# Rotary attention: one transpose for the probabilities, 32x32 value products, shared PSUM banks

### Which function is being tuned?

```python
def _L1_attn_ref(x, qkv_w, qkv_b, proj_w, proj_b):      # x is the layer norm of h
    ...
    B, S, H = x.shape
    qkv = (x @ qkv_w.T + qkv_b).reshape(B, S, 3, NUM_HEADS, HEAD_DIM)    # 12 heads of 16
    q, k, v = (qkv[:, :, 0], qkv[:, :, 1], qkv[:, :, 2])
    q = _rope(q).transpose(0, 2, 1, 3)
    k = _rope(k).transpose(0, 2, 1, 3)
    v = v.transpose(0, 2, 1, 3)
    scores = jnp.einsum('bhqd,bhkd->bhqk', q, k) / math.sqrt(HEAD_DIM)
    weights = jax.nn.softmax(scores, axis=-1)
    context = jnp.einsum('bhqk,bhkd->bhqd', weights, v)
    context = context.transpose(0, 2, 1, 3).reshape(B, S, H)
    return context @ proj_w.T + proj_b

h = h + _L1_attn_ref(_layernorm(h, axis=-1), ...)
```

### What does the change do?

The probabilities are turned by one transpose of 128x384, which leaves each sequence's 32x32 blocks at its own 32 rows. The values become 48 products of 32x32 for a tile in place of 12 of 128x128: two heads share a 32-column strip, the even head's values in its first 16 columns and the odd head's in its last 16, the rest being zero, and the two products of a strip accumulate. The four sequences go to banks 4 to 7. ScalarE fetches the result in two copies in place of one, and the projection has two products of 128 rows in place of three, with a constant row of ones in their input that carries its bias. To free banks 5 to 7, the projection goes to bank 2, which holds the values, and the two transposes and the values of the next part all go to bank 0; new waits order these uses. The stages are put into another order on TensorE and on VectorE: the projection and its addition come first.

```diff
-    TURN_BANK, VALUES_BANK = 5, 7
+    TURN_BANK, VALUES_BANK = 0, 0
     def ones(self, sp):
...
         QK, QKT = sb("qk", [P, 2 * HEADS, HP]), sb("qk_t", [P, 2, 2 * HEADS, HP])
-        PB = sb("probs_blocks", [P, 2, HEADS, P])
+        PT = sb("probs_turned", [P, 2, HEADS, 32])
         V, SC = sb("v", [P, 5, HEADS, HP]), sb("scores", [P, 3, HEADS, 32])
         top, total = sb("top", [P, HEADS]), sb("total", [P, 2, HEADS])
-        OT = sb("o_t", [P, 2, 3, P])
+        OT = sb("o_t", [P, 2, 2, P])
         norm = GroupNorm(k, "a")
...
         heads = lambda x: x.rearrange("p (h d) -> p h d", d=16)
+        own_half = lambda x: x.rearrange("p (g four) d -> p g (four d)", four=2).rearrange("p g (n d) -> p g n d", d=16)[:, :, 0:4:3, :]
         with nc.Block() as block:
...
             def _(sp):
...
                         pe.wait_ge(xt_ready.sem, xt_ready.after(t))
+                    if t >= 14:
+                        pe.wait_ge(then.vg_kept.sem, then.vg_kept.after(t - 13))
                     for c in range(NC):
...
                     last.then_inc(x_turned.sem, 1)
+                def turn_next(t):
+                    pe.wait_ge(xt_ready.sem, xt_ready.after(min(t + 13, T)))
+                    if t >= 2:
+                        pe.wait_ge(then.vg_kept.sem, then.vg_kept.after(t - 1))
+                    then.turn(pe, t)
+                def values_next(t):
+                    pe.wait_ge(then.xt_ready.sem, then.xt_ready.after(min(t + 2, T)))
+                    then.values(pe, t)
                 def qkv(t):
...
                         pe.wait_ge(v_ready.sem, v_ready.after(t))
+                    if t >= 5:
+                        pe.wait_ge(added.sem, added.after(t - 4))
                     for dst, cols in ((ps[:, 1, 0:2 * D], slice(0, 2 * D)), (ps[:, 2, 0:D], slice(2 * D, 3 * D))):
...
                         pe.wait_ge(ot_ready.sem, ot_ready.after(t))
-                    for h in range(HEADS):
-                        g, j = h // 4, h % 4
-                        last = pe.matmul(ps[32 * j:32 * j + 32, 4, g * P:(g + 1) * P], V[:, t % 5, h, :], PB[:, t % 2, h, :], start=True, stop=True)
+                    for strip in range(HEADS // 2):
+                        j, n = strip % 4, strip // 4
+                        for e in range(2):
+                            for b in range(B):
+                                rows = slice(32 * b, 32 * b + 32)
+                                last = pe.matmul(ps[32 * j:32 * j + 32, 4 + b, 32 * n:32 * n + 32], V[rows, t % 5, 2 * strip + e, :],
+                                                 PT[rows, t % 2, 2 * strip + e, :], start=(e == 0), stop=(e == 1))
                     last.then_inc(pv_in.sem, 1)
                 def project(t):
...
                         pe.wait_ge(added.sem, added.after(t))
-                    for g in range(3):
-                        last = pe.matmul(ps[:, 6, 0:D], OT[:, t % 2, g, :], w["wo"][:, g, :], start=(g == 0), stop=(g == 2))
+                    pe.wait_ge(v_ready.sem, v_ready.after(min(t + 5, T)))
+                    for g in range(2):
+                        last = pe.matmul(ps[:, 2, 0:D], OT[:, t % 2, g, :], w["wo"][:, g, :], start=(g == 0), stop=(g == 1))
                     last.then_inc(out_in.sem, 1)
...
                 pe.wait_ge(zeros_ready.sem, zeros_ready.after(1))
-                pe.wait_ge(fixed_ready.sem, fixed_ready.after(1))
-                in_stages(k, (10, scores), (7, turn), (19, lambda t: then.turn(pe, t)), (8, qkv), (13, project),
-                          (20, lambda t: then.values(pe, t)), (12, values))
+                pe.wait_ge(fixed_ready.sem, fixed_ready.after(2))
+                in_stages(k, (13, project), (7, turn), (10, scores), (19, turn_next), (8, qkv), (20, values_next), (12, values))
...
             def _(act):
...
                         act.wait_ge(pv_in.sem, pv_in.after(t - 4))
-                    act.copy(V[:, t % 5, :, 0:16], heads(ps[:, 2, 0:D])).then_inc(v_ready.sem, 1)
+                    act.copy(own_half(V[:, t % 5, :, :]), ps[:, 2, 0:D].rearrange("p (g two d) -> p g two d", two=2, d=16)).then_inc(v_ready.sem, 1)
                 def exps(t):
...
                         act.wait_ge(out_in.sem, out_in.after(t - 1))
-                    act.copy(OT[:, t % 2, :, :], ps[:, 4, 0:3 * P]).then_inc(ot_ready.sem, 1)
+                    act.copy(OT[:, t % 2, 0, :].rearrange("p (b n) -> p b n", b=B), ps[:, 4:8, 0:32])
+                    act.copy(OT[0:64, t % 2, 1, :].rearrange("p (b n) -> p b n", b=B), ps[0:64, 4:8, 32:64]).then_inc(ot_ready.sem, 1)
...
                         dve.wait_ge(pv_in.sem, pv_in.after(t - 1))
-                    for b in range(B):
-                        rows = slice(32 * b, 32 * b + 32)
-                        last = dve.transpose(PB[rows, t % 2, :, rows], SC[rows, t % 3, :, :])
-                    last.then_inc(probs_ready.sem, 1)
+                    by_rows = lambda x: x.rearrange("p h n -> p (h n)")
+                    dve.transpose(by_rows(PT[:, t % 2, :, :]), by_rows(SC[:, t % 3, :, :])).then_inc(probs_ready.sem, 1)
                 def shift(t):
...
                 def add(t):
...
                     h = k.H[:, t, :]
-                    dve.tensor_tensor(h, h, ps[:, 6, 0:D], ALU.add).then_inc(added.sem, 1)
+                    dve.tensor_tensor(h, h, ps[:, 2, 0:D], ALU.add).then_inc(added.sem, 1)
                     dve.wait_ge(added.sem, added.after(t + 1))
...
-                in_stages(k, (11, sums), (12, turn_probs), (3, by_fours(lambda g: norm.invert(dve, g))),
-                          (14, by_fours(lambda g: then.norm.invert(dve, g))), (9, turn_qk), (10, shift), (8, rotate), (13, add), (2, note_rows),
+                in_stages(k, (13, add), (11, sums), (12, turn_probs), (3, by_fours(lambda g: norm.invert(dve, g))),
+                          (14, by_fours(lambda g: then.norm.invert(dve, g))), (9, turn_qk), (10, shift), (8, rotate), (2, note_rows),
                           (21, by_fours(lambda g: then.scores(dve, g))))
...
+def by_rows(w):
+    a = np.zeros((2 * P, w.shape[1]), np.float32)
+    a[:w.shape[0]] = w
+    return a.reshape(2, P, w.shape[1]).transpose(1, 0, 2)
 def head_rows(w, bias=None):
...
     a["a1_w"] = by_chunk(i["L1_attn_qkv_w"].T, i["L1_attn_qkv_b"])
-    a["a1_wo"] = head_rows(i["L1_attn_proj_w"].T, i["L1_attn_proj_b"])
+    a["a1_wo"] = by_rows(np.concatenate([i["L1_attn_proj_w"].T, i["L1_attn_proj_b"][None]]))
     freq = (1.0 / np.float32(10000.0) ** (np.arange(0, 16, 2, dtype=np.float32) / 16)).astype(np.float32)
```

More of the change, by code:

```diff
@@ L1132, in _ @@
                 pool.memset(QK[:, :, :], 0.0)
-                pool.memset(V[:, :, 1:HEADS, 16:HP], 0.0)
-                pool.memset(V[:, :, 0, 17:HP], 0.0)
-                pool.memset(V[:, :, 0, 16:17], 1.0).then_inc(zeros_ready.sem, 1)
+                pool.memset(V[:, :, :, :], 0.0).then_inc(zeros_ready.sem, 1)
                 pool.wait_ge(zeros_ready.sem, zeros_ready.after(1))
@@ L1248, in _ @@
                 dve.memset(XT[C:P, :, :, :], 1.0)
-                dve.memset(PB[:, :, :, :], 0.0).then_inc(fixed_ready.sem, 1)
+                dve.memset(OT[64:P, :, 1, :], 0.0).then_inc(fixed_ready.sem, 1)
                 dve.wait_ge(fixed_ready.sem, fixed_ready.after(1))
+                dve.memset(OT[64:65, :, 1, :], 1.0).then_inc(fixed_ready.sem, 1)
                 k.arrived(dve, "a1")
@@ L1321, in rotary_attention @@
         zeros_ready.passed(1)
-        fixed_ready.passed(1)
+        fixed_ready.passed(2)
         for s in (xn_ready, x_turned, xt_ready, qkv_in, v_ready, turned_in, rotated, qkt_ready, scores_in, shifted, exped,
```

### What did one profiled run look like?

The page is one execution under the profiler, slowest core; times in us unless marked ns, Lnnn a source line. Parts: engine busy times, 40 slices in busy tenths (PEclk is TensorE's granted clock), DMA queues, the critical chain, the costliest instruction groups (busy, mean ns, idle before and its releaser), DMA issues. The chain is left out here.

```text
span 1176.5 us, 25125 instructions; the slowest of 8 cores (1168.8 to 1176.5 us)
## 1 busy us (share of the span) xinstructions
PE 868.5 (74%) x10060; PEld 734.4 (62%) x10060; DVE 724.8 (62%) x1988; ACT 414.1 (35%) x940; POOL 274.6 (23%) x304
## 2 busy tenths in 40 slices
PE   5568869229996277777887889986686878965538
PEld 1346758219996155565665689985554768944527
DVE  4648865603333289994897579875837862127763
ACT  3347862102221033433221454433238843221012
POOL 1333442140001474532000134431311420000000
PEclk9689989559998599989996999998889886985559
DMA  8260001540002900000000000000000025000000
GB/s 219 78 218 3 3 3 32 191 122 23 21 22 68 311 28 6 3 3 1 1 1 1 1 1 1 2 1 1 1 1 0 1 82 187 1 1 4 4 1 7
DMA packets 23827, 48.69 MB, mean 41 GB/s; under 512 B 7662, under 2 KB 18976, under 8 KB 22912
## 3 DMA queue, kind: packets, MB, share of 16 engines
q1 hardware_dynamic: 22176, 43.94, 12.1%
q0 software_dynamic: 1536, 3.15, 0.8%
HBM read 40.00 MB, written 7.08 MB: 40 GB/s over the span
## 5 line engine op out<-in xcount | busy, mean ns | idle before, releaser
L592 PE MATMUL psum<-f_xt_slot,f_slot_w 128*128 128x128 f32 x552 | 67.4, 280 | 0.0
L592 PEld LDWEIGHTS psum<-f_xt_slot,f_slot_w 128*128 128x128 f32 x552 | 65.4, 197 | 0.5 <-ACT f_xt_slot L623 0.5
L658 DVE TENSOR_TENSOR f_y<-psum,f0b_w 128x192 f32<-128x192 f32 x23 | 8.2, 358 | 68.0 <-PE psum L604 68.0
L604 PE MATMUL psum<-f_slot_w,f_hidden 128*128 128x192 f32 x276 | 48.5, 326 | 0.0
L838 DVE BATCH_NORM_STATS2 bn_stats<-residual 128x6 f32<-128x192 f32 x100 | 35.9, 359 | 18.2 <-POOL residual L1128 15.2
L1122 POOL DMA_INDIRECT taken_rows<-routed_y,token_row x16 | 16.0, 1000 | 126.2 <-POOLq L552 123.6
L604 PEld LDWEIGHTS psum<-f_slot_w,f_hidden 128*128 128x128 f32 x276 | 44.4, 190 | 0.0
L346 PE MATMUL psum<-f_xt,f_w 128*128 128x256 f32 x168 | 42.3, 402 | 0.5 <-PEq L1028 0.5
L2856 PE MATMUL psum<-a_w,a_weighed_t 128*128 128x192 f32 x160 | 32.1, 352 | 13.9 <-ACT a_weighed_t L2908 13.9
L645 DVE COPY f_slot_w<-f0a_w 128x1536 f32 x23 | 21.8, 953 | 29.3 <-PE psum L592 28.6
L1368 PE MATMUL psum<-f_xt,f_wqk 128*128 128x128 f32 (+1 forms) x256 | 36.2, 291 | 3.9 <-DVE f_probs_blocks L1486 3.9
(11 more groups left out here) (514 smaller groups left out, 2522.2 us busy)
## 6 DMA issues: line engine op xcount, KB each, us to landing
f0a_w<-in_f0a_w SPq DMA_DIRECT2D x1, 6144.0 KB, 21.3
f0b_w<-in_f0b_w SPq DMA_DIRECT2D x1, 5376.0 KB, 19.5
f_w<-in_f_w SPq DMA_DIRECT2D x1, 4096.0 KB
tok_x<-in_tok_x SPq DMA_DIRECT2D x4, 896.0 KB, 13.1
f2late_w<-in_f2late_w SPq DMA_DIRECT2D x1, 3072.0 KB, 13.4
routed_x<-tok_zeros SPq DMA_DIRECT2D x1, 2208.0 KB, 18.5
routed_y<-f_y SPq DMA_DIRECT2D x23, 96.0 KB, 1.6
f_x_sorted<-routed_x SPq DMA_DIRECT2D x2, 768.0 KB, 9.3
```

The lines of the kernel that those rows point to most:

```text
L592: last = pe.matmul(ps[:, 2 + 2 * (s % 2) + f // HALF, f % HALF * P:(f % HALF + 1) * P], w1s[:, s % RING, c, f * P:(f + 1) * P], XT[:, s % ...
L604: last = pe.matmul(ps[:, 6 + s % 2, 0:D], hid[:, s % 2, f * P:(f + 1) * P], w2s[:, s % RING, f, :], start=(f == 0), stop=(f == NF - 1))
```

### How long did it take before?

| | |
|---|---|
| time, median of 3 runs | 1181.54 us (1181.02 to 1181.6) |
| the profiled execution: its time, and its span on the slowest core | 1178.35 us, 1176.5 us |
| spans of the eight cores | 1168.8 to 1176.5 us |
| the stage: first gather to the last copy of the next part's values | 376.5 to 547.2 us |
| 440 to 520 us of it, busy per 20 us: VectorE | 19.28, 19.16, 19.30, 18.92 us |
| the same: TensorE matmuls | 14.17, 13.28, 16.84, 16.16 us |
| the same: ScalarE | 5.42, 9.23, 9.04, 7.64 us |
| the same: granted TensorE clock | 0.91, 1.00, 1.00, 1.00 of full speed |

### What did the forecast say?

VectorE was taken to bound the stage before the change and TensorE after it. A gain of 12 us over 16 tiles less 5 us lost in the tail made -7 us: 1174.5 us, range 1163 to 1187.

### Faster or slower?

The edit cost 1.5% of the run time.

The changed kernel takes 1202.44 us in the median (1193.2 to 1225.96) against 1181.57 us: a ratio of 1.0148, with a 95% interval of 1.009 to 1.0206. In the longest run one die had a lower clock, and the ratio leaves that run out. The profiled execution took 1202.83 us, its slowest core spans 1199.4 us.

The account below looks back on a forecast made before the run.

Parts of the forecast that it names:

- VectorE's four transposes of 2.26 us a tile become one of about 0.5: VectorE, turning the probabilities: falls from 6.9 to some 5.2 us a tile, 27 us gone if nothing else came to bind.
- TensorE becomes the bound: In the stage's tiles: TensorE, busy 16.8 of 20 us or 5.8 us a tile before, binds once VectorE is relieved.
- The 32x32 value products cost what the scores' do, 1.04 us a tile: TensorE's value products: 96 instructions of 32x32, priced like the scores at 1.04 us a tile against 0.93 before.
- the case against: Value products not running side by side: three times their price, TensorE 8.2 us a tile, about 1205 us; chance of slower 0.19.
- TensorE's own work falls to about 5.5 us a tile: TensorE, per tile: from 5.8 us, with a cheaper projection and slightly dearer value products, to about 5.5 us.
- the handover stalls it by 0.8 more: Between value products and next projection: two copies of perhaps 0.28 us and handshakes stall TensorE some 0.8 us a tile.
- 12 us are gained over 16 tiles: Whole stage before the tail's loss: 6.2 us a tile, a gain of 0.75 us times 16 tiles.
- the projection, forecast to save 0.4 us: TensorE's projection: loses a third of its work, 0.4 us a tile, from 17.1 us over 14 tiles.
- The tail loses 5 us: Stage's tail: about 1.1 us joins the next part's 1.52 us one-bank chain per tile, for some five to seven tiles.
- the 7 us that the stage was to gain: Whole stage: the forecast sum of -7 us, from 12 us gained and 5 us lost in the tail.

### Why was the prediction wrong?

The main cause: to free PSUM banks, the change put the transposes and the values of the next layer part into one bank. Near the end of the stage, where little else is left for TensorE, this made transpose, copy, product and copy of each tile one chain with gaps, and TensorE's granted clock fell to 0.50 (1.2 GHz) and stayed there. From the last copy of an attention output to the last copy of the next part's values the stage took 28.5 us where it had taken 13.7. With a bank of its own for the values of the last twelve tiles, and all else of the change kept, that stretch took 13.6 us and the kernel 0.995 of the time before (0.9926 to 0.9973), against 1.0148 for the change as it was. The kernel before with the shared bank alone took 1.0085.

Point by point:

- *VectorE's four transposes of 2.26 us a tile become one of about 0.5.* Right: 0.52 us.
- *TensorE becomes the bound.* Right: VectorE now waits 22.6 us over 14 tiles for the projection.
- *The 32x32 value products cost what the scores' do, 1.04 us a tile; the case against is that four row groups in one strip of columns don't run side by side.* Right, and the case against did not come: their 96 instructions take 1.02 us at full clock, exactly as the scores' 96. The Trainium skill (TensorEngine Tiling (Array Packing), Key Properties) says that different tiles can load weights and multiply in parallel, and the trace agrees: one instruction shows as about 0.2 us long, and 96 take 1.02 us in either arrangement.
- *TensorE's own work falls to about 5.5 us a tile, the handover stalls it by 0.8 more, and 12 us are gained over 16 tiles.* The stall was about right: 0.9 us a tile in the mean of the middle of the stage, 0.5 in some tiles and up to 1.6 where the copies stood in ScalarE's list behind an exponential and a table load of 1.28 us. The work was set too low: TensorE was busy for 5.9 us a tile, and the projection, forecast to save 0.4 us, saved 0.2 (at full clock its six instructions took 1.14 us before, its four take 0.92 after). A tile step there took 7.0 us, not 6.2, and the eleven steps gained 3.3 us where 8 were forecast. With the copies moved ahead of the exponentials, and the values of the tail in their own bank, the wait was 0.52 us and these steps gained 7.7. The last four tile steps gained nothing in any kernel. TensorE's standstill of 1.4 to 2.0 us among the value products of tile 12 lies in them, and what causes it was not found.
- *The tail loses 5 us: with the transposes in the values' bank, product, copy and handshakes join one chain.* This is the step that failed. The chain was seen, and its length at full clock was about right: 2.6 us a tile forecast, 2.36 measured when added products kept TensorE busy in the gaps, 6.0 us in all (the forecast's own 1.1 us for five to seven tiles make 5.5 to 7.7). But every duration was taken at full clock. In the chain the four product instructions took 1.86 us in place of 1.00, and a tile 3.43 us. The half clock cost 8.8 us in the tail and about 4 us in the four tiles before it, all of it in the five cores where it fell earlier: 13 us together.

Between the 7 us that the stage was to gain and the 14.0 that it lost in the median core lie 21 us. The clock makes 13 of them, the middle of the stage 5, the last four tiles, which were to gain 3, another 3, and the chain at full clock 1 (medians of parts do not add up exactly). So most of the miss is the clock, but not all of the forecast gain: with the clock kept up by added products the stage still took 2.8 us more than before (173.7 against 170.9), and the kernel 1.0029 of the time.

That the clock hung on TensorE's gaps is shown by a run with two products of 128x128 added in each gap of the chain: work that nobody needs shortened the stage by 11.2 us (184.9 to 173.7), and the granted clock was 1.00 in all eight cores from the last attention output to the last value tile, where it had been 0.50 to 0.60. The Trainium skill (TensorE: Matmul & The Clock Gate, Part 1: The HAM clock gate (the "warmup" mystery)) says that half the clock is the default and that activity releases it, and the trace agrees: 0.50 in the chain with its gaps, 1.00 with the gaps filled.

That the chain forms at all is a matter of the bank: a transpose of one tile may not be written while ScalarE still copies another out of the same bank, and the waits that the change added order these uses. The Trainium skill (PSUM — Partial Sum Buffer, PSUM bank collisions raise a hardware error) says that two engines must not use one bank in the same 32 partitions at once, whatever the bytes. No run here shows the error itself.

Of the whole rise of 1.48%, some 17.5 us, the stage accounts for 14.0 us in the median core and 15.3 between the slowest cores of the two profiles. The rest was not pinned down; the part of the kernel behind the stage did not change in the median core (628.5 us against 628.8).

### What carries over to other kernels?

A bank that is freed by sharing another is paid for where the sharers run alone, at the ends of a pipeline, so cost the sharing there, and see whether a bank whose user has already finished can take one of them. When a change leaves TensorE with short products between waits, price them at the half clock too, and look at the granted clock by stretches, not at the busy share. When a copy becomes the link between two products, look at what stands ahead of it in its engine's list, table loads above all.

### What had not been expected of the hardware

The clock stayed at 0.50 for 31 to 58 us, from core to core, although TensorE's longest wait in the chain's steady part was about half a microsecond at a time (0.48 and 0.46 us), and its matmuls show as busy for 3.2 to 4.1 of every 5 us there. With the values in bank 1 the same stretch ran at full clock, with waits of 0.31 us and products of 1.00 us every 1.52 us. Two products of 128x128 in each gap of the chain were enough to keep the clock up: with them the granted clock of the slowest core was 1.00 from 520 to 540 us.
